# A second layer norm by row sums on VectorE and squares on ScalarE, in a two-layer graph network

### Which function is being tuned?

```python
def _layernorm(x, axis=-1, eps=1e-05):
    m = jnp.mean(x, axis=axis, keepdims=True)
    v = jnp.var(x, axis=axis, keepdims=True)
    return (x - m) / jnp.sqrt(v + eps)

# layer 0
Xw = X @ Wv + bv
sj, si = Xw @ aw[:d, 0], Xw @ aw[d:, 0]
e = leaky_relu(sj[:, None, :] + si[:, :, None] + ab[0], negative_slope=0.2)
alpha_matrix = A * exp(e)
transition = alpha_matrix / (sum(alpha_matrix, axis=-1, keepdims=True) + 1e-12)
H, Xk = 0, X
for k in range(3):
    H = H + Xk @ Wk[k] + bk[k]
    Xk = einsum('bij,bjd->bid', transition, Xk)
x = _layernorm(x + relu(H))

# layer 1
deg = sum(adj, axis=-1, keepdims=True)
agg = einsum('bij,bjf->bif', adj, x) / maximum(deg, 1e-6)
x = _layernorm(x + relu(concatenate([x, agg], axis=2) @ W.T))
```

### What does the change do?

For the second layer norm of graphs 0 to 25, the sum of y2 is made per block with an accumulator output that gives the row sums, and VectorE turns these into minus the mean. ScalarE squares y2 plus minus the mean, and its accumulator output gives the sum of squares around the mean. GpSimd makes the inverse deviation from that in one operation fewer. The other six graphs keep bn_stats and bn_aggr. ScalarE's new step stands behind the copy of xw in its iteration.

```diff
+    BY_SQUARES = TAIL - 3
...
+            def deviation_of_squares():
+                nc.gpsimd.tensor_scalar(ln_var[:, 1], squares2[:], 1.0 / D, LN_EPS, ALU.mult, ALU.add)
+                gp.drain()
+                nc.gpsimd.tensor_tensor(ln_rstd[:, 1], ln_var[:, 1], minus_half[:], ALU.pow)
+                gp.drain()
+                nc.gpsimd.tensor_tensor(ln_shift[:, 1], minus_mean2[:], ln_rstd[:, 1], ALU.mult)
+
             def normalise_second(c):
                 if here(c):
-                    gp.wait_ge(v_mv2, done(c))
+                    if c < BY_SQUARES:
+                        gp.wait_ge(a_squares, done_block(c, NB - 1))
+                    else:
+                        gp.wait_ge(v_mv2, done(c))
                     if here(c - 2):
                         gp.wait_ge(s_res[c % 2], landed(c - 2))
-                    deviation(1, mv2)
+                    if c < BY_SQUARES:
+                        deviation_of_squares()
+                    else:
+                        deviation(1, mv2)
...
+            def second_squares(c):
+
+                if here(c):
+                    act.wait_ge(v_mv2, done(c))
+                    for b in range(NB):
+                        nc.scalar.activation(squares[:, b], y2[:, b], ACT.Square, bias=minus_mean2[:, b:b + 1],
+                                             accum_out=squares2[:, b:b + 1]).then_inc(a_squares, 1)
...
                 high_e(k)
                 copy_xw(k)
+                second_squares(k - 3)
                 high_g(k - 2, 0)
...
-                    nc.vector.scalar_tensor_tensor(y2[:], ag_bank(c)[:, :, 0:D], 0.0, x1[:, c % 4], ALU.max,
-                                                   ALU.add).then_inc(v_y2, 1)
+                    if c < BY_SQUARES:
+                        for b in range(NB):
+                            last = nc.vector.scalar_tensor_tensor(y2[:, b], ag_bank(c)[:, b, 0:D], 0.0, x1[:, c % 4, b],
+                                                                  ALU.max, ALU.add, accum_out=sum2[:, b:b + 1])
+                    else:
+                        last = nc.vector.scalar_tensor_tensor(y2[:], ag_bank(c)[:, :, 0:D], 0.0, x1[:, c % 4], ALU.max,
+                                                              ALU.add)
+                    last.then_inc(v_y2, 1)
 
             def second_statistics(c):
                 if here(c):
-                    statistics(c, y2, v_y2, bn2, mv2, v_mv2)
+                    if c < BY_SQUARES:
+                        dve.wait_ge(v_y2, done(c))
+                        nc.vector.tensor_scalar(minus_mean2[:], sum2[:], -1.0 / D, None, ALU.mult).then_inc(v_mv2, 1)
+                    else:
+                        statistics(c, y2, v_y2, bn2, mv2, v_mv2)
```

More of the change, by code:

```diff
@@ L82, in build @@
         mv1, mv2 = sb("mv1", [P, NB, 2]), sb("mv2", [P, NB, 2])
+        sum2, minus_mean2, squares2 = sb("sum2", [P, NB]), sb("minus_mean2", [P, NB]), sb("squares2", [P, NB])
+        squares = sb("squares", [P, NB, D])
         ln_var, ln_rstd, ln_shift = (sb(f"ln_{name}", [P, 2, NB]) for name in ("var", "rstd", "shift"))
@@ L147, in build @@
         g_xt, g_at, g_e, g_v, g_xw0 = sem("g_xt"), sem("g_at"), sem("g_e"), sem("g_v"), sem("g_xw0")
+        a_squares = sem("a_squares")
         g_ln1, g_res = sem("g_ln1"), sem("g_res")
```

### Where does the old version spend its time?

How to read it: one execution, slowest core, us unless ns; L and a number is a source line. 1 busy time by engine, 2 the same in 40 slices (tenths; PEclk the granted TensorE clock), 3 DMA queues, 4 the chain that set the end, 5 groups by cost and what they waited for, 6 DMA issues and landing times.

```text
span 413.9 us, 8141 instructions
## 1 busy us (share of the span) xinstructions
PE 397.1 (96%) x2538; PEld 358.5 (87%) x2538; DVE 336.5 (81%) x896; ACT 267.7 (65%) x551; POOL 304.5 (74%) x482
## 2 busy tenths in 40 slices
PE   5999999999999999999999999999999999999882
PEld 4887999998899999989999998999999899889772
DVE  2598888888988888888888888888888888877885
ACT  3567676667667766766776667677666766766541
POOL 0045777788888777888877788887778888886563
PEclk9999999999999999999999999999999999999998
DMA  7856443433444443344444333444433342110002
GB/s 189 178 92 120 85 104 88 91 73 86 97 78 103 94 90 73 88 92 79 101 96 94 70 90 89 82 98 103 90 87 72 88 94 57 54 51 25 28 25 76
DMA packets 150345, 35.91 MB, mean 87 GB/s; under 512 B 132256, under 2 KB 149792, under 8 KB 150304
## 3 DMA queue, kind: packets, MB, share of 16 engines
q1 hardware_dynamic: 149600, 34.75, 39.2%
q10 hardware_dynamic: 704, 0.66, 0.6%
HBM read 27.00 MB, written 8.39 MB: 85 GB/s over the span
## 4 chain that ended last, share of the span: by engine, by line
PE 84%; issue 4%; POOLq 3%; POOL 3%; ACT 2%; DMA 2%; DVE 1%; ACTq 0%; DVEq 0%
PE vh_ps L879 30%; PE go_ps L879 29%; PE u_ps L879 11%; PE e_ps L879 10%; PE ta_ps L887 3%; PE u_ps L912 2%; DMA wv<-in_L_gnn_Wv 2%; POOLq L249 1%; POOLq L247 1%; POOL res L298 1%; POOL xw L282 1%; ACT xw L376 0%; ACT x L433 0%; DVE score_scratch L556 0%; POOL v_lo L241 0%
## 5 line engine op out<-in xcount | busy, mean ns | idle before, releaser
L241 POOL TENSOR_TENSOR xt_lo<-xt,xt_hi 128x512 fp32r<-128x512 f32 x30 | 39.2, 1307 | 21.2 <-ACT xt_hi L351 21.2
L248 POOL TENSOR_TENSOR ln_rstd<-ln_var,minus_half 128x2 f32<-128x2 f32 x63 | 44.3, 704 | 8.9
L241 POOL TENSOR_TENSOR v_lo<-v,v_hi 128x512 fp32r<-128x512 f32 x30 | 39.1, 1302 | 14.2 <-ACT v_hi L351 14.0
L415 ACT ACTIVATE xwx<-go_ps 128x256 f32<-128x256 f32 x60 | 23.1, 384 | 40.3 <-PE go_ps L879 36.9
L581 DVE BATCH_NORM_STATS2 bn<-y 128x6 f32<-128x256 f32 x126 | 47.1, 416 | 1.0
L282 POOL TENSOR_TENSOR xw<-xw,bias 128x512 f32<-128x512 f32 x32 | 41.7, 1304 | 3.6 <-ACT xw L376 3.6
L351 ACT ACTIVATE v_hi<-v 128x512 fp32r<-128x512 f32 x32 | 20.2, 631 | 35.4 <-DVE v L729 35.2
L879 PE MATMUL vh_ps<-w_lo,xt_hi 128*128 128x512 f32 x128 | 42.7, 415 | 0.3 <-DVE v L729 0.3
L241 POOL TENSOR_TENSOR at_lo<-at,at_hi 128x512 fp32r<-128x512 f32 x31 | 40.4, 1303 | 2.6 <-ACT at_hi L351 2.6
L658 DVE SCALAR_TENSOR_TENSOR e_ps<-e_ps,row_inv,xw 128x256 f32<-128x256 f32 x64 | 28.3, 488 | 15.9 <-PE e_ps L879 15.8
L245 POOL TENSOR_TENSOR ln_shift<-mv,minus_one 128x2 f32<-128x2 f32 x63 | 12.8, 203 | 37.4 <-DVE mv L584 37.2
(11 more groups left out here) (132 smaller groups left out, 1219.4 us busy)
## 6 DMA issues: line engine op xcount, KB each, us to landing
x<-in_x SPq DMA_DIRECT2D x32, 256.0 KB, 2.8
adjs<-in_adj SPq DMA_DIRECT2D x128, 64.0 KB, 2.5
result<-res SPq DMA_DIRECT2D x31, 256.0 KB, 2.1
xs<-in_x SPq DMA_DIRECT2D x120, 64.0 KB, 2.5
wk<-in_L_gnn_Wk SPq DMA_DIRECT2D x3, 256.0 KB, 7.7
wcat<-in_L_gnn_W SPq DMA_DIRECT2D x1, 512.0 KB, 5.3
bk<-in_L_gnn_bk SPq DMA_DIRECT2D x1, 384.0 KB, 4.9
aw<-in_L_gnn_aw ACTq DMA_DIRECT2D x1, 256.0 KB, 4.7
```

Source lines behind the costliest of these rows:

```text
L241: nc.gpsimd.tensor_tensor(dst, src, hi.bitcast(f32), ALU.subtract).then_inc(finished, 1)
L248: nc.gpsimd.tensor_tensor(ln_rstd[:, layer], ln_var[:, layer], minus_half[:], ALU.pow)
L415: nc.scalar.activation(xwx[:, c % 2, b], go_bank(c)[:, b, D:2 * D], ACT.Copy)
```

### How long did it take before?

| | before |
|---|---|
| time, median of 3 runs | 415.64 us (415.56 to 415.94) |
| the profiled execution | 416.01 us, span 413.9 us |
| TensorE (PE) busy | 397.1 us, 96% of the span |
| VectorE (DVE) busy | 336.5 us, 81% |
| ScalarE (ACT) busy | 267.7 us, 65% |
| GpSimd (POOL) busy | 304.5 us, 74% |
| bn_stats (L581), 126 times | 47.1 us, 416 ns each |
| chain that ended last | PE 84%, issue 4%, POOLq 3%, POOL 3%, ACT 2%, DMA 2%, DVE 1% |

### Did it help?

Change in run time: +0.55%.

| | before | after |
|---|---|---|
| time, median of 5 runs each | 415.80 us | 418.13 us (417.25 to 419.69) |
| ratio | | 1.0055, 95% interval 1.0032 to 1.0078 |
| the profiled execution | 416.01 us, span 413.9 us | 417.54 us, span 415.5 us |
| VectorE busy | 336.5 us | 339.4 us |
| ScalarE busy | 267.7 us | 292.9 us |

A forecast was written before the change was run, and what follows sets the result against it. TensorE, busy without a gap in the steady stretch, was taken to bound the kernel; other engines' savings and added work end in slack, zero for each of 26 graphs, tail code unchanged, giving 415.7 us, range 415.1 to 416.4.

The forecast's parts named there:

- TensorE sets the end, and only a delay that reaches a matmul can cost: Steady stretch: TensorE busy 12.00 of 12.00 us, so savings on other engines gain nothing and only delays reaching matmuls cost.
- twenty-six times zero is zero: Sum over the 26 changed graphs: no gain or loss per graph, so none in all.
- The squares fit into ScalarE's idle time: ScalarE behind the copy of xw: two squares of 1.2 to 1.6 us fit 2.08 us idle, less 0.3 late start.
- VectorE saves about 0.6 us per graph, GpSimd one operation, and neither gives anything back: Steady stretch: VectorE's net saving goes into its wait for the next product; edge weights start about 0.3 us later, in slack.
- tiny scale: VectorE, per graph: one added scale instruction called tiny, with no time of its own given.
- A second function table as the way to slower: ScalarE: Square needs another table, two loads per graph overrun slack by 0.5 to 1 us, near 435 us; slower overall 0.10.
- The tail keeps its code: End of the kernel, after the changed graphs: code unchanged, with no gain or loss counted there.

### Why was the prediction wrong?

**The outcome and its main cause.** The prediction was 415.7 us, no change; the kernel became 0.55% slower (418.13 against 415.80 us). The main cause is where the four new tensors lie. They were allocated ahead of the split weights w2, w10 and wax and moved them by 2,144 bytes per partition. TensorE has no gap in the steady stretch, and it takes 12,050 ns per graph in place of 12,000, because the matmuls that stream w10 (the vh product) and w2 (the u product) are some nanoseconds slower: twelve of vh take 2,878 ns in place of 2,849, twelve of u 1,462 in place of 1,431. The kernel before with the same four tensors allocated there and used by nothing took 417.52 us against 415.85 (ratio 1.0045, 1.0029 to 1.0062) and had the new period of 12,050 ns. The changed kernel with them allocated last took 416.15 us (1.0013, 0.9996 to 1.0030) and had the old period of 12,000 ns. Between the starts of the matmuls at 19.7 and 352.3 us, the delay of the changed kernel grew by 1.38 us.

**TensorE sets the end, and only a delay that reaches a matmul can cost.** The first half was right: TensorE was busy 12.00 us of a 12.00 us window before and after, at a granted clock of 1.00. The second half is the step that failed. It looked for a cost only in waits, and took the matmuls' own durations as given, however the program's memory was laid out. The sum "twenty-six times zero is zero" should have been about 28 times 0.05 us. In the trace of after the signature was there to be read: twelve vh matmuls 2.80 us where they took 2.77, twelve u matmuls 1.46 for 1.43, no idle time ahead of any, and at most 6 ns of change in any other group.

**The squares fit into ScalarE's idle time.** Right, and by more than was thought. Two squares of 0.50 us, overlapped with accumulator reads of 0.19 us each, took the idle time ahead of the next work, a copy called xwx, from 1.31 to 0.26 us, so 1.05 us, where 1.2 to 1.6 were predicted; the idle time behind it went from 0.77 to 0.80 us. The Trainium skill, "ScalarE: Activation LUTs", section "What ACT_TABLE_LOAD costs", gives an activation with a pointer bias 280 ns plus 0.833 ns per column, an estimate of 493 ns for 256 columns; the trace agrees, with 498 ns.

**VectorE saves about 0.6 us per graph, GpSimd one operation, and neither gives anything back.** That nothing comes back was right: the changed kernel with the old layout had the old period. But VectorE saved nothing. Its "tiny scale" of 128x2 took 1.01 us, as much as the statistics it replaced (1.06 us), and VectorE's busy time rose from 336.5 to 339.4 us; it had the slack. The edge weights started 0.09 us later after the start of the addition ahead of them, not 0.3 (0.68 in place of 0.59 us), as the two additions of 0.42 us follow each other after 0.34 us. ScalarE's wait for the edge weights grew from 0.24 to 0.34 us per graph. GpSimd's busy time fell by 3.6 us and TensorE did not feel it.

**A second function table as the way to slower.** It did not come: the trace has one table load of 1.28 us before and after, and the squares have no idle time ahead of them. Its price did not follow from the prediction's own terms either: two loads of 1.28 us and 1.2 to 1.6 us of squares are 3.8 to 4.2 us, which is 2.0 to 2.4 us over the 1.78 us of idle time that it counted, and not 0.5 to 1.

**The tail keeps its code.** The code was kept, but not its time: a pause of 0.44 us on GpSimd and one of 0.44 us on VectorE delayed TensorE by 0.24 and 0.23 us. They are in all three runs of the changed instructions and in none of the old ones, whatever the addresses; why they stand there is open. With the 1.38 us of the steady stretch and the little that the slower matmuls add behind it, this is about 1.9 us, and the measured 2.3 us (1.3 to 3.2) has room for it. The profiled spans differ by only 1.5 us, since in that execution the first product started 0.44 us earlier, after a shorter wait of VectorE for the first loads (7.2 in place of 7.6 us); by 19.7 us this lead was 0.38 us.

**What stays open.** Why one address is slower than another. A shift of the weights by 32 bytes gave 12,043 ns per graph, by 2,144 bytes 12,050, by 2,176 bytes 12,020 (u slower by 13 ns, vh by 35, one of the two groups that stream wax faster by 31). A rule by the start within 64 bytes foretold 12,000 for the last and fell. With 32 bytes, two groups whose operands had not moved changed too, by -9 and +6 ns. Which other access the slow matmuls meet, if it is one, wasn't tried.

### What carries over to other kernels?

When an engine is full and a change gives it nothing to do, compare the durations of its own instructions before and after, not only its waits; 50 ns per graph, spread over 24 of its 78 matmuls, came to 1.4 us here. A new buffer is a change of its own: allocate it behind the tensors that TensorE streams, or time once the old kernel with the new buffers in it and unused, before the new work is blamed or praised. Here 0.45% in a kernel bound by TensorE was nothing but the layout. And price a tiny instruction by its row, not by its size: the scale of 128x2 took 1.01 us.

### What did the runs show of the hardware?

- In this kernel the time of matmuls that stream float32r weights depends on where the weights lie in SBUF, with TensorE busy without a gap at a granted clock of 1.00: the same twelve matmuls with 512 columns took 2,849, 2,878, 2,884 and 2,891 ns at four placements of w10, and the same twelve with 258 columns 1,431 to 1,462 ns at four placements of w2. The loss follows the tensor in the main: with w10 and wax moved and w2 left in place, the u group kept 1,432 ns. But with a shift of 32 bytes the e group, whose operands had not moved, took 1,423 ns in place of 1,432.
- It can also gain: the second half of the go product took 1,373 ns at one placement, 1,404 at the old one.
- The Trainium skill, "SBUF — State Buffer", section "Operand start alignment", asks that an operand starts at a multiple of its element size, and says of this rule that it is about legality, not speed. The runs agree: all of these placements are multiples of 32 bytes and meet it, and their times differ.
- The pattern is repeatable to a nanosecond per group between two programs that share a layout, one with the squares and one without: at the old addresses 12,000 ns per graph in both, at the new ones 12,050.
- ScalarE's accumulator output is an instruction of its own of 190 ns, but in this timeline the second square starts 0.50 us after the first (206.56 against 206.06). VectorE's read is 84 ns, and the second addition starts 0.34 us after the first.
- A VectorE scale of 128x2 from SBUF to SBUF took 1,007 to 1,018 ns in all 26 graphs, while the 128x2 operations that read PSUM took 120 and 160 ns. Each ended 24 to 31 ns after the GpSimd operation that ran beside it. That it waited for GpSimd wasn't tested.
